# Weight blocks laid over partitions p and p+64, with the partner maximum and the cap made on ScalarE

## What was changed

The host permutes the rows and columns so that a block of 32 lies on partitions p and p+64, 16 chunks on each (the outputs are put back the same way). The shuffle of DVE becomes two half-partition activations on ACT, which also scale and bound (`partner_max`); DVE joins scale and maximum into one scalar_tensor_tensor. The cap TW is made on ACT from LW. The last multiply of a pair is one instruction in place of two. The tree steps are put between the long steps in another order. In the quantization of activations two half-partition copies stand in for the shuffle.

```diff
                     elif s == T4:
                         h.wait_ge(v_tree, n + T3)
+                        if k:
+                            h.wait_ge(a_sw, 2 * k)
                         h.tensor_tensor(AMW[:].rearrange("p (w m) -> p w m", w=2),
                                         t4[:, :, 0], t4[:, :, 1], Alu.max).then_inc(v_tree, 1)
-                    elif s == TSH:
-                        h.wait_ge(v_tree, n + T4)
-                        h.stream_shuffle(SWW[:].bitcast(F32), AMW[:].bitcast(F32), SWAP).then_inc(v_tree, 1)
                     elif s == TMX:
-                        h.wait_ge(v_tree, n + TSH)
-                        h.tensor_tensor(AMW[:], AMW[:], SWW[:], Alu.max).then_inc(v_tree, 1)
-                    elif s == TES:
+                        h.wait_ge(a_sw, 2 * k + 2)
+                        h.scalar_tensor_tensor(ESW[:], AMW[:], 0.874 / 4, SWW[:], Alu.mult, Alu.max
+                                               ).then_inc(v_tree, 1)
+                    elif s == TL:
                         h.wait_ge(v_tree, n + TMX)
-                        h.tensor_scalar(ESW[:], AMW[:], 0.874 / 4, 2.0 ** -100, Alu.mult, Alu.max
-                                        ).then_inc(v_tree, 1)
-                    elif s == TL:
-                        h.wait_ge(v_tree, n + TES)
                         if k:
                             h.wait_ge(v_b, k)
+                            h.wait_ge(a_tw, k)
                         h.tensor_scalar(LW[:].bitcast(U16), ESW[:].bitcast(U16), EXP_BITS, EXP_BITS,
                                         Alu.bitwise_and, Alu.bitwise_xor).then_inc(v_tree, 1)
-                    elif s == TT:
-                        if k:
-                            h.wait_ge(v_pm, k)
-                        h.tensor_scalar(TW[:].bitcast(U16), ESW[:].bitcast(U16), EXP_BITS, 0x40,
-                                        Alu.bitwise_and, Alu.bitwise_or).then_inc(v_tree, 1)
...
-                        for t in range(2):
+                    for t in range(2):
+                        if following:
+                            tree_step(kk, T1 + t)
+                        if this:
                             n = 2 * k + t
...
-                    if kk < NPAIR:
-                        tree_step(kk, T1)
-                    if k < NPAIR:
+                    if following:
+                        tree_step(kk, T3)
+                    if this:
                         h.wait_ge(a_p, k + 1)
-                        h.wait_ge(v_tree, TREE * k + TT)
                         h.tensor_tensor(w4(P[:]), w4(P[:]), bcw(TW[:]), Alu.min).then_inc(v_pm, 1)
-                    if kk < NPAIR:
-                        tree_step(kk, T2)
-                    if k < NPAIR:
+                    if following:
+                        tree_step(kk, T4)
+                    if this:
                         h.wait_ge(v_pm, k + 1)
-                        for t in range(2):
-                            n = 2 * k + t
-                            h.tensor_tensor(nt(n), nt(n).bitcast(I16), P[:, t * 2048:(t + 1) * 2048],
-                                            Alu.mult).then_inc(v_q, 1)
-                    if kk < NPAIR:
-                        tree_step(kk, T3)
+                        h.tensor_tensor(npair(k), npair(k).bitcast(I16), P[:], Alu.mult).then_inc(v_q, 1)
+                    if following:
+                        tree_step(kk, TMX)
                         tree_step(kk, TA)
-                        tree_step(kk, T4)
...
-                    if kk < NPAIR:
-                        tree_step(kk, TSH)
+                    if following:
+                        tree_step(kk, TL)
                     if ke >= 1 and is_gu(ke - 1) and (ke - 1) % PPG != HC - 1:
                         block_max((ke - 1) % PPG, HC + gu_no(ke - 1))
-                    if kk < NPAIR:
-                        for s in (TMX, TES, TL, TT):
-                            tree_step(kk, s)
...
+                def partner_max(k):
+
+                    h.wait_ge(v_tree, TREE * k + T4)
+                    for to, of in halves:
+                        h.activation(SWW[to, :], AMW[of, :], Act.Identity, bias=least_col[of, :],
+                                     scale=0.874 / 4).then_inc(a_sw, 1)
...
+                        h.wait_ge(v_tree, TREE * k + TL)
+                        h.activation(TW[:].bitcast(U16), LW[:].bitcast(U16), Act.Identity,
+                                     bias=cap_col, scale=-1.0).then_inc(a_tw, 1)
                         h.wait_ge(v_b, k + 1)
...
                     if k + 2 < NPAIR:
-                        lift(k + 2)
+                        lift(k + 2, 0)
+                    if k + 1 < NPAIR:
+                        partner_max(k + 1)
+                    if k + 2 < NPAIR:
+                        lift(k + 2, 1)
```

More of the change, by code:

```diff
@@ L27 @@
 EXP_BITS = 0x7F80
-SWAP = [i ^ 1 for i in range(32)]
-TREE = 10
-T1, T2, T3, TA, T4, TSH, TMX, TES, TL, TT = range(1, TREE + 1)
+ORDER = np.array([[32 * (p % 64) + 16 * (p // 64) + c for c in range(HC)] for p in range(128)])
+TREE = 7
+T1, T2, T3, T4, TMX, TA, TL = range(1, TREE + 1)
 def is_gu(k):
@@ L53, in build_program @@
     woT = din("woT", [D, H])
-    cst = din("cst", [128, 3 * 128 + 5])
+    cst = din("cst", [128, 3 * 128 + 7])
     wall = din("wall", [NTILE * 128, HC * 128])
@@ L76, in build_program @@
         SQT = sb("SQT", T, F32)
-        CST = sb("CST", 3 * 128 + 5, F32)
+        CST = sb("CST", 3 * 128 + 7, F32)
         ZRP = sb("ZRP", 128, F32)
@@ L81, in build_program @@
         M_sb, mask_sb, ones_sb = CST[:, 0:128], CST[:, 128:256], CST[:, 256:384]
-        z_col, gate_col, flag_col, eps_col, bits_col = [CST[:, 384 + j:385 + j] for j in range(5)]
+        z_col, gate_col, flag_col, eps_col, bits_col, cap_col, least_col = [
+            CST[:, 384 + j:385 + j] for j in range(7)]
         ps = lambda b, n=512: PS[:, b * 512: b * 512 + n]
@@ L94, in build_program @@
         npair = lambda k: N[:, (2 * k % NQ) * 2048:(2 * k % NQ + 2) * 2048]
+        halves = ((slice(0, 64), slice(64, 128)), (slice(64, 128), slice(0, 64)))
         w4 = lambda ap, c=HC: ap.rearrange("p (w c m) -> p w c m", w=2, c=c)
@@ L147, in build_program @@
             sem("p_S0"), sem("p_ND"), sem("p_wo"), sem("p_sq"), sem("p_sx"))
-        a_z, a_p, a_s, a_ab, a_f8, a_ev = (sem("a_z"), sem("a_p"), sem("a_s"), sem("a_ab"),
+        a_z, a_sw, a_tw, a_p, a_s, a_ab, a_f8, a_ev = (sem("a_z"), sem("a_sw"), sem("a_tw"), sem("a_p"), sem("a_s"), sem("a_ab"),
                                            sem("a_f8"), sem("a_ev"))
@@ L339, in _ @@
                             free_banks(n)
-                        h.wait_ge(v_q, 2 * k + 4)
+                        h.wait_ge(v_q, k + 2)
                         for c in range(HC):
@@ L347, in _ @@
                             free_banks(n)
-                            h.wait_ge(v_q, n + 1)
+                            h.wait_ge(v_q, k + 1)
                             for c in range(HC):
@@ L471, in block_scales @@
                 def block_scales(q):
-                    n = 5 * q
+                    n = 6 * q
                     h.wait_ge(v_ax, (HC - 1) * (q + 1))
@@ L478, in block_scales @@
                         h.wait_ge(d_acc[0], 16 * 8 * (q - 1))
-                    h.stream_shuffle(INV.bitcast(F32), AMX[:].bitcast(F32), SWAP).then_inc(v_sc, 1)
-                    h.wait_ge(v_sc, n + 1)
+                    for to, of in halves:
+                        h.tensor_copy(INV[to, :], AMX[of, :]).then_inc(v_sc, 1)
+                    h.wait_ge(v_sc, n + 2)
                     h.tensor_tensor(AMX[:], AMX[:], INV, Alu.max).then_inc(v_sc, 1)
-                    h.wait_ge(v_sc, n + 2)
+                    h.wait_ge(v_sc, n + 3)
                     h.tensor_scalar(AMX[:], AMX[:], 32.0, 2.0 ** -95, Alu.mult, Alu.max).then_inc(v_sc, 1)
-                    h.wait_ge(v_sc, n + 3)
+                    h.wait_ge(v_sc, n + 4)
                     h.tensor_single_scalar(SC.bitcast(U16), AMX[:].bitcast(U16), EXP_BITS,
@@ L493, in quant_chunks @@
                     n0 = HC * q
-                    h.wait_ge(v_sc, 5 * q + 5)
+                    h.wait_ge(v_sc, 6 * q + 6)
                     for c in range(HC + 3):
@@ L586, in _ @@
                 for k in range(NPAIR + 2):
-                    kk = k + 1
-                    if k < NPAIR:
+                    kk, ke = k + 1, k - 2
+                    this, following = k < NPAIR, k + 1 < NPAIR
+                    if this:
                         zb = w4(Z[k % 2][:])
@@ L600, in _ @@
                                             Z[k % 2][:, t * 2048:(t + 1) * 2048], Alu.mult).then_inc(v_n, 1)
-                    if kk < NPAIR:
-                        tree_step(kk, T1)
-                    if k < NPAIR:
+                    if following:
+                        tree_step(kk, T3)
+                    if this:
                         h.wait_ge(a_p, k + 1)
```

(77 more changed lines are left out.)

## The program it belongs to

```python
def _quantize_mx(x, ebits, mfrac, emax_elem, max_norm):
    xb = x.reshape(shp[:-1] + (shp[-1] // BLOCK, BLOCK))        # BLOCK = 32
    amax = jnp.max(jnp.abs(xb), axis=-1, keepdims=True)
    sexp = jnp.floor(jnp.log2(jnp.where(amax == 0, 1.0, amax))) - emax_elem
    scale = jnp.exp2(jnp.clip(sexp, -SCALE_EMAX, SCALE_EMAX))
    return (_quantize_elem(xb / scale, ebits, mfrac, max_norm) * scale).reshape(shp)

q_act = lambda x: _quantize_mx(x, 2, 3.0, 2.0, 7.5)
q_w = lambda w: _quantize_mx(w, 2, 1.0, 2.0, 6.0)
mx_linear = lambda x, w: einsum('bsh,oh->bso', q_act(x), q_w(w))
y = mx_linear(silu(mx_linear(x, w_gate)) * mx_linear(x, w_up), w_down)   # 2048 -> 8192 -> 2048
```

## Where the time went without the edit

| | |
|---|---|
| timed, median of 3 runs | 2268.09 us (2267.57 to 2272.87) |
| the profiled execution: its time, and the span of its slowest core | 2266.57 us, 2265.0 us |
| DVE busy | 2046.2 us, 90% of the span |
| PE busy, ACT busy | 1591.0 us (70%), 1072.0 us (47%) |
| chain that ended last | DVE 45%, issue 41%, PE 7%, DMA 2%, ACT 2% |
| one gate-and-up pair on DVE, from one L592 to the next (1014.14 to 1031.96) | 17.82 us |
| one down pair of the first three groups (734.54 to 751.05) | 16.51 us |
| one down pair of the last group (2115.13 to 2139.03) | 23.90 us |

### Its profile

How to read it: one execution, slowest core, us unless ns; L and a number is a source line. 1 busy time by engine, 2 the same in 40 slices (tenths; PEclk the granted TensorE clock), 3 DMA queues, 4 the chain that set the end, 5 groups by cost and what they waited for, 6 DMA issues and landing times.

```text
span 2265.0 us, 21442 instructions; the slowest of 8 cores (2240.9 to 2265.0 us)
## 1 busy us (share of the span) xinstructions
PE 1591.0 (70%) x6724; PEld 698.7 (31%) x6724; DVE 2046.2 (90%) x2303; ACT 1072.0 (47%) x658; POOL 44.4 (2%) x52
## 2 busy tenths in 40 slices
PE   5764037888658988886588888865888888654660
PEld 3521013333223333332233333322333333222220
DVE  2258799999999999999999999999999999996988
ACT  2312345555545555555455555554555555542320
POOL 0000000000001000000010000000100000000000
PEclk9766569999878999998799999987899999876885
DMA  8301523333317853323178533331785333324103
GB/s 263 112 0 46 195 75 112 112 112 113 132 51 173 187 163 112 112 112 126 51 178 186 166 112 112 112 119 51 185 184 166 114 112 112 114 82 175 56 0 148
DMA packets 50368, 274.21 MB, mean 121 GB/s; under 512 B 5584, under 2 KB 5712, under 8 KB 24144
## 3 DMA queue, kind: packets, MB, share of 16 engines
q1 hardware_dynamic: 43344, 247.68, 30.3%
q0 software_dynamic: 6912, 25.17, 7.7%
HBM read 230.89 MB, written 41.94 MB: 120 GB/s over the span
## 4 chain that ended last, share of the span: by engine, by line
DVE 45%; issue 41%; PE 7%; DMA 2%; ACT 2%; DVEq 1%; SPq 1%; ACTq 0%
DVE Z L592 9%; DVE N L599 7%; DVE N L613 6%; DVE TR L517 5%; DVE TR L521 2%; DMA W<-wall 2%; PE PS L296 2%; DVE AB L499 1%; DVE SWW L534 1%; DVE AMW L537 1%; PE PS L324 1%; DVE AMW L530 1%; DVE RAW L503 1%; PE PS L264 1%; DVE ESW L540 1%
## 5 line engine op out<-in xcount | busy, mean ns | idle before, releaser
L324 PE MATMUL PS<-XQ,N 128*128 128x512 bf16 x4096 | 955.3, 397 | 291.0 <-DVE N L613 152.8
L324 PE MATMUL PS<-RAW,N 128*128 128x512 bf16 x2048 | 492.5, 403 | 257.9 <-DVE RAW L507 146.5
L324 PEld LDWEIGHTS PS<-XQ,N 128*128 128x128 bf16 x4096 | 411.0, 101 | 835.8 <-issue 402.8
L773 ACT ACTIVATE P<-Z,CST 128x4096 uint16<-128x4096 uint16 x96 | 356.0, 3709 | 333.4 <-DVE Z L592 333.4
L736 ACT ACTIVATE Z<-W 128x2048 bf16<-128x2048 bf16 x192 | 366.7, 1910 | 183.0 <-DMA W<-wall 149.8
L599 DVE TENSOR_TENSOR N<-W,Z 128x2048 int16<-128x2048 f32 x192 | 431.4, 2289 | 17.4 <-DVE Z L592 16.4
L324 PEld LDWEIGHTS PS<-RAW,N 128*128 128x128 bf16 x2048 | 206.1, 102 | 544.3 <-issue 339.8
L613 DVE TENSOR_TENSOR N<-N,P 128x2048 bf16<-128x2048 int16 x192 | 226.1, 1220 | 0.1
L592 DVE TENSOR_TENSOR Z<-Z,LW 128x4096 bf16<-128x4096 bf16 x96 | 220.1, 2293 | 0.4 <-DVE TW L551 0.3
L606 DVE TENSOR_TENSOR P<-P,TW 128x4096 bf16<-128x4096 bf16 x96 | 219.3, 2285 | 0.0
L718 ACT ACTIVATE AB<-RAW 128x1024 bf16<-128x1024 bf16 x75 | 79.3, 1057 | 293.4 <-DVE RAW L559 264.4
(11 more groups left out here) (135 smaller groups left out, 879.0 us busy)
## 6 DMA issues: line engine op xcount, KB each, us to landing
W<-wall SPq DMA_DIRECT2D x192, 1024.0 KB, 5.5
acc<-SCI POOLq DMA_DIRECT2D x24, 512.0 KB, 6.8
acc<-AB POOLq DMA_DIRECT2D x24, 512.0 KB, 8.7
RAW<-xT SPq DMA_DIRECT2D x16, 512.0 KB, 19.9
W<-xP SPq DMA_DIRECT2D x8, 1024.0 KB, 6.2
acc<-RAW SPq DMA_DIRECT2D x16, 512.0 KB, 2.6
XQ<-acc SPq DMA_DIRECT2D x16, 256.0 KB, 7.3
RAW<-acc SPq DMA_DIRECT2D x16, 256.0 KB, 10.6
```

The source lines that it names most:

```text
L324: mm = h.matmul(ps(bank(n) + th), nt(n)[:, c * 128:(c + 1) * 128], rhs[:, th * 512:(th + 1) * 512], start=c == 0, stop=c == HC - 1)
L773: h.activation(P[:].bitcast(U16), Z[k % 2][:].bitcast(U16), Act.Identity, bias=bits_col, scale=-1.0).then_inc(a_p, 1)
```

## A guess before measuring

VectorE was taken to bound the 96 pairs, busy without a gap. Saving 1.20 us a pair, 115 us over 96, plus about 5 us over 24 down pairs, gave 2149 us, range 2135 to 2172.

## Measured

New time over old: 0.9518, so faster.

The changed kernel takes 2160.88 us (median of 4 runs, 2143.18 to 2169.18) where the kernel before took 2267.83 us beside it: a ratio of 0.9518, 95% interval 0.9489 to 0.9546, 107 us less. The profiled execution took 2162.5 us, with a span of 2161.0 us on its slowest core, core 2.

The account below looks back on a forecast made before the run.

Parts of the forecast that it names:

- the sum of a pair: VectorE's steps in a gate-and-up pair, 17.82 us before: 1.20 us saved, with about 0.2 more in down pairs.
- the joined step: On VectorE, scale and maximum made one step, estimated at 0.30 us from the 0.29 of the maximum.
- the level: Small VectorE step that stays after the joined step, estimated at about 0.15 us.
- from the minimum to its successor: On VectorE, T1 goes between wide minimum and first multiply: 2.46 us becomes about 2.20, 0.25 saved.
- ScalarE and PE have room: ScalarE is only half busy; PE needs 13.97 us a pair at full clock and should keep up near 16.6.
- the exchange: Round trip to ScalarE: two small activations, under 1 us, covered by the 2.2 us of the last multiply.
- steps removed: Shuffle to next wide minimum on VectorE: 1.33 us without the block maximum, joined step and level stay, 0.88 saved.
- a wait that the order hides: First multiply on VectorE no longer stands idle behind the minimum, since T1 goes between: 0.25 us saved.
- late weights: Late tile holds first lift and exchange; VectorE stands about 1.5 us every pair, 144 us lost, 2292 us; slower: chance 0.03.
- the activation quantization: Quantization of activations, where half copies replace the shuffle: claimed to stay about even.

## Review

### Why the prediction was right, and where its reasons were not

**The main cause.** VectorE bounds 96 pairs, and its period for a gate-and-up pair fell from 17.82 to 16.63 us, for an undisturbed down pair from 16.51 to 15.09. Dependent steps that stood in a row, where VectorE had to finish one before it could start the next, now have an independent step between them: the scale took 0.40 us from start to start in a row and 0.14 with another step behind it, the maximum 0.39 and 0.20, the wide minimum 2.46 and 2.21. With the order of the steps alone changed, and all old operations kept on VectorE, the pair fell by 0.72 us, 0.70 of it in these three steps, and the kernel took 2203.47 us, 64 of the 107 us. The work moved to ScalarE and joined gives the other 43, but only in that order: with the new parts in the old order the kernel took 2264.33 us, 4 us less than before (ratio 0.9982, interval 0.9964 to 0.9999).

**Right: the sum of a pair.** The prediction took VectorE's rows from start to start, put in the new steps, and came to 1.20 us saved in a gate-and-up pair and 1.4 in a down pair; 1.19 and 1.42 were measured. (Its terms add to 120 us, which gives 2148 us and not the 2149 stated.) Its estimate of 0.30 for the joined step was 0.34, of 0.15 for the level 0.14, of 2.20 from the minimum to its successor 2.21.

**Right: ScalarE and PE have room.** The prediction let the exchange run under the last multiply and gave its two activations less than 1 us. They took 1.04, slightly more, and were done about 1 us before VectorE wanted the result; on the slowest core VectorE waited for them once, 1.2 us. PE waited 1.12 to 2.65 us a pair for VectorE and did not become the limit.

**Wrong in its reason: which part earns the gain.** The prediction called VectorE busy without a gap, and booked 0.88 of the 1.20 us to steps removed, with the waits between them in one sum, and only 0.25 to a wait that the order hides. VectorE had gaps: 0.17 us before the level and 0.17 before the first multiply in nearly every pair, 32 us together on the slowest core. And the removed steps are not worth 0.88 by themselves: in the old order the new parts shortened the gate-and-up pair by only 0.40 us (17.42), because the level still waited 0.24 us for the joined step and the first multiply 0.17 for the minimum, and they made the down pair 0.50 longer (17.01), because there the joined step also stood 1.24 us for the exchange. The order alone was worth 0.72 us of the gate-and-up pair, the moved and joined work 0.47 on top of it. What the row of small steps cost was mostly its waits.

**Missed: where a late tile would bite.** The prediction named late weights as its way to the other side, but through the first lift and the exchange, in every pair. It was the second lift (ScalarE taking the magnitudes of a pair's second tile), and T1, the first step of the next pair's tree on VectorE, which needs that lift. In the first down group of the slowest core, weight tiles needed about 11.9 us to land, T1 stands right behind the minimum in the new order, and VectorE waited six times, 13.6 us. A core without these waits covered the pairs in 1766.5 us against 1782.3. On the core that sets the time, these waits are about as large as the distance between the 2149 us forecast and the 2160.88 measured; this is read from one execution, and the runs of the changed kernel spread from 2143 to 2169 us. With the accumulating transfers, which add the down products to the result in memory, cut to an eighth, the tiles of that stage landed in 4.9 us and no core had the waits; the kernel took 2151.33 us, too near to show the gain by its time alone.

Late tiles alone do not make these waits. With the new parts in the old order they landed as late (medians of 10.3 to 12.2 us) and no core waited: T1 stood 4.4 us behind the start of the first multiply, where the new order has it 1.1 us ahead of it, and a down pair took 17.01 us and not 15.09. By these rows VectorE lost 7.5 us of room for a late tile, some 5.6 by T1's place and 1.9 by the shorter period (an estimate; no run moved T1 alone). With the order alone changed T1 was as early and no core waited, but there the tiles landed in 5.2 to 8.4 us. Two things stay open: why the full transfers make the tiles this late only together with the new parts (the kernel before has the same transfers and tiles at 5.7 to 8.0 us), and why the waits gather on some of the cores.

**Mis-sized: the activation quantization.** The prediction held it to be even. From its last block maximum, with the wait ahead of it, to its first product it took 4.69 us (core 6) in place of 3.85 (core 1 of the kernel before). The two half copies take 0.88 where the shuffle took 0.72, and the block maximum waits 0.64 us for ScalarE, which needs 1.06 us to take the magnitudes of the up product just made. ScalarE itself stood idle 1.88 us for that product, so its new work is not the reason: in the kernel before, VectorE's row of small steps lay between the up product and this block maximum and covered those magnitudes, and now only the level and one block maximum lie there. The period of a quantization, which holds one pair too, fell by 0.3 us only. This holds for the four quantizations that have such a block maximum ahead of them; together they gave back about 3.4 us.

### What to carry to other kernels

When an in-order engine has no idle time to speak of, still look at short dependent instructions in a row, from start to start: here a step of 0.23 us cost 0.40 where the next step needed its result, and 0.14 where an independent step came next. Reorder before moving work to another engine, and move it only where the round trip has an independent step to hide under; the same move was worth 43 us on top of the new order and 4 us in the old one, where the dependent steps still stood in a row and the down pairs had no cover. And a shorter period, or a wait set earlier in it, leaves less room in the ring from a freed buffer to its next use: work out what the transfer in that ring may take in the stage where the queues are busiest.

### What the runs showed of the hardware

A ScalarE activation of 64x256 with a bias column took 506 ns, more than the 416 ns that a line through the 1,057 ns of 1,024 and the 1,911 ns of 2,048 elements gives, both over all partitions and without a bias column (an estimate from those rows). Half the partitions saved nothing: in the same trace an activation of 128x256 with a bias column took 497 ns. The Trainium skill, ScalarE: Activation LUTs, section "What ACT_TABLE_LOAD costs", states about 280 ns + 0.833 ns per element for an activation with a bias operand, 493 ns for 256 elements by estimate; the measured 506 ns agrees.

The joined scalar_tensor_tensor on 256 bf16 columns took 424 ns, a tensor_tensor of the same size 294 ns in the same trace. A tensor_scalar of that size took 227 ns. Joining still paid in the new order, as one step of 0.34 us from start to start stands for two.
